# Storing the low parts of an encoder's weights in DRAM in the first half's steps and loading them in the second half's

**Profiler page.** The page is one execution under the profiler, slowest core; times in us unless marked ns, Lnnn a source line. Parts: engine busy times, 40 slices in busy tenths (PEclk is TensorE's granted clock), DMA queues, the critical chain, the costliest instruction groups (busy, mean ns, idle before and its releaser), DMA issues.

```text
span 3496.2 us, 39400 instructions
## 1 busy us (share of the span) xinstructions
PE 2922.7 (84%) x12376; PEld 2376.3 (68%) x12376; DVE 1652.1 (47%) x1726; ACT 934.1 (27%) x1487; POOL 2052.0 (59%) x1657
## 2 busy tenths in 40 slices
PE   9999999999989898999888997766676899646356
PEld 7878878788877676877777786655555677534235
DVE  0130111120216654122755225878796888685953
ACT  3242113242012242103142201221123333232332
POOL 6434226444176477766467854578776667685641
PEclk9999999999999999999999998888889999878678
DMA  5323334323354434346434345444436333221110
GB/s 165 97 86 97 109 137 135 100 82 97 107 157 135 123 94 127 120 141 185 117 97 126 118 138 187 129 134 130 122 118 199 122 125 108 85 80 52 43 48 18
DMA packets 323217, 401.06 MB, mean 115 GB/s; under 512 B 23921, under 2 KB 172401, under 8 KB 322546
## 3 DMA queue, kind: packets, MB, share of 16 engines
q1 hardware_dynamic: 283776, 324.08, 31.1%
q10 hardware_dynamic: 38258, 74.86, 5.9%
q0 software_dynamic: 1024, 0.07, 0.1%
HBM read 315.03 MB, written 83.89 MB: 114 GB/s over the span
## 4 chain that ended last, share of the span: by engine, by line
issue 36%; POOL 32%; PE 14%; DVE 9%; DMA 4%; ACT 2%; SPq 2%; POOLq 1%; ACTq 0%; DVEq 0%
POOL w_lo L489 16%; POOL pv L517 5%; PE ps L1031 5%; PE ps L1032 4%; PE ps L1033 4%; POOL pv L521 4%; POOL a_lo L489 2%; DMA vv<-qkv_scratch 1%; POOL ao L523 1%; POOL rl L603 1%; POOL strength L538 1%; POOL rows L593 1%; DVE prod L1275 1%; DVE ww L1522 1%; DVE cc L1500 1%
## 5 line engine op out<-in xcount | busy, mean ns | idle before, releaser
L489 POOL TENSOR_TENSOR w_lo<-raw,w_hi 128x512 fp32r<-128x512 f32 x792 | 1129.1, 1435 | 1103.2 <-ACT w_hi L701 1102.2
L701 ACT ACTIVATE w_hi<-raw 128x512 fp32r<-128x512 f32 x792 | 491.0, 629 | 1767.7 <-PE ps L1033 1410.0
L1031 PE MATMUL ps<-w_hi,a_hi 128*128 128x512 f32 x1568 | 638.6, 407 | 178.7 <-POOL w_lo L489 139.8
L1031 PE MATMUL ps<-a_hi,w_hi 128*128 128x512 f32 x1456 | 603.6, 415 | 178.3 <-POOL w_lo L489 88.2
L1032 PE MATMUL ps<-w_lo,a_hi 128*128 128x512 f32 x1568 | 632.0, 403 | 0.0
L1033 PE MATMUL ps<-w_hi,a_lo 128*128 128x512 f32 x1568 | 630.4, 402 | 0.0
L1032 PE MATMUL ps<-a_lo,w_hi 128*128 128x512 f32 x1456 | 590.1, 405 | 0.0
L1033 PE MATMUL ps<-a_hi,w_lo 128*128 128x512 f32 x1456 | 588.6, 404 | 0.0
L1031 PEld LDWEIGHTS ps<-w_hi,a_hi 128*128 128x128 f32 x1568 | 308.5, 197 | 259.5 <-POOL w_lo L489 154.9
L1031 PEld LDWEIGHTS ps<-a_hi,w_hi 128*128 128x128 f32 x1456 | 288.3, 198 | 256.8 <-POOL w_lo L489 104.4
L1033 PEld LDWEIGHTS ps<-w_hi,a_lo 128*128 128x128 f32 x1568 | 307.3, 196 | 66.2
(11 more groups left out here) (126 smaller groups left out, 3072.5 us busy)
## 6 DMA issues: line engine op xcount, KB each, us to landing
raw<-enc_w SPq DMA_DIRECT2D x560, 256.0 KB, 2.7
qkv_scratch<-stage ACTq DMA_DIRECT2D x192, 256.0 KB, 2.3
qk<-qkv_scratch SPq DMA_DIRECT2D x128, 256.0 KB, 4.9
raw<-xs SPq DMA_DIRECT2D x96, 256.0 KB, 2.8
vv<-qkv_scratch SPq DMA_DIRECT2D x64, 256.0 KB, 5.2
att_scratch<-ao SPq DMA_DIRECT2D x64, 256.0 KB, 3.3
raw<-wo SPq DMA_DIRECT2D x64, 256.0 KB, 4.8
at_in<-att_scratch ACTq DMA_DIRECT2D x16, 1024.0 KB, 8.5
```

The source lines that it names most:

```text
L489: pool.tensor_tensor(lo, raw[:, j, 0:width], hi.bitcast(F32), ALU.subtract)\
L701: act.activation(dst, raw[:, j, 0:width], ACT.Identity).then_inc(hi_done, 1)
L1031: pe.matmul(out, lh, rh, start=start, stop=False)
```

**Timings so far.**

| | before |
|---|---|
| time, median of 3 runs | 3499.68 us (3499.55 to 3509.2) |
| time of the profiled execution | 3499.21 us |
| its span | 3496.2 us |
| TensorE matmul busy | 2922.7 us (84%) |
| GpSimd busy | 2052.0 us (59%) |
| VectorE busy | 1652.1 us (47%) |
| ScalarE busy | 934.1 us (27%) |
| DMA moved | 401.06 MB, mean 115 GB/s |

**Reference program.**

```python
def enc(W1, b1, g, be, W2, b2):
    h = gelu(_ln(x @ W1.T + b1, g, be), approximate=False)    # x: 1024 x 2048, W1: 2048 x 2048
    return (h @ W2.T + b2).reshape(Bsz, N, D)                  # W2: 2048 x 2048, N = 4, D = 512
sr, si = enc(er_W1, ...), enc(ei_W1, ...)
q, k, v = s @ Wq.T + bq, s @ Wk.T + bk, s @ Wv.T + bv          # for r and i, 512 x 512 each
...  # attention over the 4 positions, Wo, int_W, phase mixing, meas_M, post_W, top layers
```

**Patch.** In steps 0 and 1 each weight's `w_lo`, once made, is also stored to a DRAM scratch `enc_lo` (SyncE issues the store; GpSimd waits for it before it writes the slot again). In steps 2 and 3 GpSimd makes low parts of x only; ScalarE issues a DMA from `enc_lo` into the slot of `w_lo` as soon as TensorE has released it, and TensorE waits for `hi_done` and that DMA. `raw` is refilled once ScalarE has read it. GpSimd's `value` calls in those steps are no longer placed between the subtractions. Loops of SyncE and GpSimd over steps and chunks are written out. The core of the diff:

```diff
@@ -67,6 +67,9 @@
 RAW_MIX0 = STEPS * RAW_STEP
 USE_MIX0 = STEPS * USE_STEP
 TAIL0 = HALVES * RAW_MIX
+LOWS_E0 = 2 * RAW_STEP
+LOWS_E1 = LOWS_E0 + 2 * KX
+USE_ROUNDS = USE_STEP // RING
...
+        enc_lo = nc.dram_tensor("enc_lo_scratch", [2, USE_STEP, P, 512], F32).ap()
...
+        lo_stored = [sem(f"lo_stored{j}") for j in range(RING)]
+        lo_loaded = [sem(f"lo_loaded{j}") for j in range(RING)]
...
@@ -241,6 +247,22 @@
                 sp.wait_ge(lo_done, chunk + 1)
                 sp.dma_start(raw[:, j, 0:cols_], src).then_inc(raw_loaded[j], 16)
+            def reload(chunk, j, src, lows, cols_=512):
+                sp.wait_ge(hi_done, chunk - (RING - 1))
+                sp.wait_ge(lo_done, lows)
+                sp.dma_start(raw[:, j, 0:cols_], src).then_inc(raw_loaded[j], 16)
+            def load_late(chunk, j, src, cols_=512):
+                sp.wait_ge(lo_done, chunk + (LOWS_E1 - RAW_MIX0 + 1))
+                sp.dma_start(raw[:, j, 0:cols_], src).then_inc(raw_loaded[j], 16)
+            def store_lo(t, chunk, use, j):
+                sp.wait_ge(lo_done, chunk + (RING + 1))
+                sp.dma_start(enc_lo[t, use], w_lo[:, j, :].bitcast(F32)).then_inc(lo_stored[j], 16)
...
+            QUADS = (USE_STEP - KX) // RING
+            def last_lows(t):
+                for j in range(RING):
+                    store_lo(t, (t + 1) * RAW_STEP - RING + j, USE_STEP - RING + j, j)
+            def first_start(t):
+                c0 = t * RAW_STEP
+                for q in range(KX // 2):
+                    for j in range(RING):
+                        k, c = 2 * q + j // 2, c0 + RING * q + j
+                        load(c, j, xs[0, k] if j % 2 == 0 else enc_w[t, k])
+                        if q and j % 2:
+                            store_lo(t, c - RING, k - 2, (k - 2) % RING)
+                        elif t and q == 0 and j == RING - 1:
+                            last_lows(t - 1)
+            def first_quads(t, first, last):
+                c0 = t * RAW_STEP + 2 * KX
+                for q in range(first, last):
+                    for j in range(RING):
+                        load(c0 + q * RING + j, j, enc_w[t, q * RING + (KX + j)])
+                        store_lo(t, c0 + q * RING + (j - RING), q * RING + (KX + j - RING), j)
+            def first_quad(t):
+                c0 = t * RAW_STEP + 2 * KX
+                for j in range(RING):
+                    load(c0 + j, j, enc_w[t, KX + j])
+                    if j % 2:
+                        k = KX - 2 + j // 2
+                        store_lo(t, t * RAW_STEP + 2 * k + 1, k, k % RING)
+            def first_step(t):
+                first_start(t)
+                first_quad(t)
+                first_quads(t, 1, QUADS)
             def step_start(c0, half, enc, first=0, last=KX // 2):
-                with sp.Fori(first, last) as q:
+                for q in range(first, last):
                     for j in range(RING):
                         k = q * 2 + j // 2
                         src = xs[half, k] if j % 2 == 0 else enc_w[enc, k]
-                        load(c0 + q * RING + j, j, src)
+                        reload(c0 + q * RING + j, j, src, RING + LOWS_E0 + KX * enc + q * 2 + (j // 2 - 1))
             def step_quads(c0, enc, first, last):
-                with sp.Fori(first, last) as q:
+                for q in range(first, last):
                     for j in range(RING):
-                        load(c0 + 2 * KX + q * RING + j, j, enc_w[enc, q * RING + (KX + j)])
-
-            QUADS = (USE_STEP - KX) // RING
-            with sp.Fori(0, 2) as t:
-                step_start(t * RAW_STEP, 0, t)
-                step_quads(t * RAW_STEP, t, 0, QUADS)
-
-            with sp.Fori(0, 2) as e:
+                        reload(c0 + 2 * KX + q * RING + j, j, enc_w[enc, q * RING + (KX + j)],
+                               RING + LOWS_E0 + KX * (enc + 1))
+            first_step(0)
+            first_step(1)
+            for e in range(2):
                 c0, i0, i1 = e * RAW_STEP + 2 * RAW_STEP, e * 2, e * 2 + 1
-                step_start(c0, 1, e, 0, 3)
+                if e == 0:
+                    for j in range(RING):
+                        load(c0 + j, j, xs[1, j // 2] if j % 2 == 0 else enc_w[0, j // 2])
+                    last_lows(1)
+                step_start(c0, 1, e, 1 - e, 3)
...
-                    load(RAW_MIX0 + TAIL0 + half * RAW_TAIL + 4 * q + j, j, src, width)
+                    load_late(RAW_MIX0 + TAIL0 + half * RAW_TAIL + 4 * q + j, j, src, width)
...
+            sp.wait_ge(hi_done, RAW_MIX0)
             mix_quads(0, 0, (0,))
...
                                base=0, pattern=[[-1, P]], channel_multiplier=1).then_inc(consts, 1)
-            def low(chunk, j, hi, lo, width=512):
+            def low(chunk, j, hi, lo, width=512, stored=None):
                 pool.wait_ge(hi_done, chunk + 1)
+                if stored is not None:
+                    pool.wait_ge(lo_stored[stored[0]], 16 * stored[1] + 16)
                 pool.tensor_tensor(lo, raw[:, j, 0:width], hi.bitcast(F32), ALU.subtract)\
                     .then_inc(lo_done, 1)
@@ -493,14 +560,22 @@
                 for j in range(RING):
                     low(chunk + j, j, w_hi[:, j, :], w_lo[:, j, :])
-            def step_start(c0):
+            def first_start(t):
+                c0 = t * RAW_STEP
                 for k in range(KX):
                     low(c0 + 2 * k, 2 * k % RING, a_hi[:, k, :], a_lo[:, k, :])
-                    low(c0 + (2 * k + 1), (2 * k + 1) % RING, w_hi[:, k % RING, :], w_lo[:, k % RING, :])
-
-            def step_quads(c0, first, last):
-                with pool.Fori(first, last) as q:
-                    lows(c0 + 2 * KX + q * RING)
+                    low(c0 + (2 * k + 1), (2 * k + 1) % RING, w_hi[:, k % RING, :], w_lo[:, k % RING, :],
+                        stored=(k % RING, t * USE_ROUNDS + k // RING))
+            def first_quads(t, first, last):
+                for q in range(first, last):
+                    for j in range(RING):
+                        low(t * RAW_STEP + 2 * KX + q * RING + j, j, w_hi[:, j, :], w_lo[:, j, :],
+                            stored=(j, q + (t * USE_ROUNDS + KX // RING)))
+            def x_lows(c0):
+                for k in range(KX):
+                    low(c0 + 2 * k, 2 * k % RING, a_hi[:, k, :], a_lo[:, k, :])
             def value(it, g, r, k=None):
...
-            with pool.Fori(0, 2) as t:
-                step_start(t * RAW_STEP)
-                step_quads(t * RAW_STEP, 0, QUADS)
+            for j in range(RING):
+                pool.sem_inc(lo_stored[j], 16)
+            for t in range(2):
+                first_start(t)
+                first_quads(t, 0, QUADS)
...
-                step_start(c0)
-                step_quads(c0, 0, 12)
-                for g in range(G):
-                    r = 0
-                    for q in range(12 + 4 * g, 16 + 4 * g):
-                        for j in range(RING):
-                            low(c0 + (2 * KX + q * RING + j), j, w_hi[:, j, :], w_lo[:, j, :])
-                            if q % 4 and j < 3 and r < 8:
-                                value(i0, g, r)
-                                r += 1
-                cq = c0 + (2 * KX + 28 * RING)
-                lows(cq)
-                values(i1, 0)
-                lows(cq + RING)
-                values(i1, 1)
-                for r in range(3):
-                    value(i1, 2, r)
-                lows(cq + 2 * RING)
-                for r in range(3, 8):
-                    value(i1, 2, r)
-                values(i1, 3)
+                x_lows(c0)
+                for it in (i0, i1):
+                    for g in range(G):
+                        values(it, g)
             pool.sem_inc(sup_step, 12)
...
-            def high(chunk, use, j, dst, width=512):
-
-                act.wait_ge(raw_loaded[j], chunk_loads(chunk, j))
+            def high(chunk, use, j, dst, width=512, lo=None):
                 if use is not None:
                     act.wait_ge(chunk_used, use + 1)
+                if lo is not None:
+                    src, slot = lo
+                    act.dma_start(w_lo[:, slot, 0:width].bitcast(F32), src).then_inc(lo_loaded[slot], 16)
+                act.wait_ge(raw_loaded[j], chunk_loads(chunk, j))
                 act.activation(dst, raw[:, j, 0:width], ACT.Identity).then_inc(hi_done, 1)
...
                 for k in range(first, last):
                     high(t * RAW_STEP + 2 * k, None, 2 * k % RING, a_hi[:, k, :])
-                    high(t * RAW_STEP + (2 * k + 1), t * USE_STEP + k, (2 * k + 1) % RING, w_hi[:, k % RING, :])
+                    high(t * RAW_STEP + (2 * k + 1), t * USE_STEP + k, (2 * k + 1) % RING, w_hi[:, k % RING, :],
+                         lo=lo_of(t, k, k % RING))
+            def lo_of(t, use, j):
+                return (enc_lo[t - 2, use], j) if t >= 2 else None
...
```

(58 more changed lines are left out.)

**Estimate beforehand.** The prediction took TensorE to set the encoder's pace, with GpSimd's late w_lo making it wait in the second half. It summed 3500 - 75 (waits) + 8 (first-half stalls) + 20 (late w_lo loads) = 3453 us, range 3415 to 3510.

**Outcome.** The kernel now needs 2.3% less time.

The changed kernel takes 3421.22 us, median of 4 runs (3415.56 to 3422.97); the kernel before took 3500.17 us beside it (4 runs, 3499.55 to 3509.2). The ratio is 0.9766, 95% interval 0.9746 to 0.9786: 79 us faster. The profiled execution spans 3421.1 us.

A forecast was written before the change was run, and what follows sets the result against it.

The forecast's parts named there:

- GpSimd alternating between subtractions and weighted sums made TensorE wait 75 us: Second half of the encoder: GpSimd makes low parts and weighted sums by turns; TensorE waits 75 us for w_lo, 29 waits.
- only TensorE's waits for w_lo lie on the path: Second half: of about 400 us of GpSimd's subtractions removed, only the 75 us of TensorE's waits shorten the kernel.
- 8 us of stalls in the first half for the stores: First half, 16 uses with x: three transfers fall in each 2.7 us; 8 us of stalls allowed.
- the DMA share: Encoder: forecast to rise from 0.36 to about 0.65 in the first half, from 0.49 to near 0.8 in the second.
- the ring of four slots: First half: a w_lo slot is rewritten 11 us later, a store lands in about 2.7 us, so its wait is hidden.
- 20 us of new waits in the second half: Second half: some w_lo loads come late behind bursts of qk loads at 4.9 us each; 20 us allowed.
- The strongest way to slower: Second half: w_lo loads as late as raw loads (15.8 us), 16 bursts cost 123 us, giving 3548 us; slower 0.17.
- The forecast of 47 us: Whole kernel: the predicted saving, 75 us of waits removed less 8 us and 20 us of new stalls.

**Why the prediction was right in direction and short in size.**

The main cause of the gain: GpSimd's 280 subtractions of 1.4 us in steps 2 and 3 stood on TensorE's path, and the change took them off it. With everything of the kernel before left in place and only these subtractions cut from 512 to 64 columns (0.4 us), steps 2 and 3 lost 60.9 us, where the change took 72.2 from them (5.2 of the 60.9, but 1.7 of the 72.2, are a shorter wait for VectorE's `hid`), and the kernel took 3435.57 us against 3495.74. The forecast, 3453 us, named the right engine and the right waits; the measured 3421.22 us lies 6 us above the lower end of its range, mainly because one term, TensorE's slower clock behind a wait, was missing from the sum.

- **That GpSimd alternating between subtractions and weighted sums made TensorE wait 75 us: right on the 75 us, too narrow on the reason.** The kernel before shows 74.1 us in steps 2 and 3, and a subtraction plus a weighted sum takes 3.6 us against TensorE's 2.7 us a chunk. But 22.4 us of the waits lie 60 to 195 us into a step, where no sums run; leaving the sums out kept 22.8 us there and saved 40.2 us in all. In that place SyncE issues nothing from 1104.0 to 1116.8 us, where its program waits for VectorE before the `qk` loads, and then four raw chunks come at once (the changed kernel has the same pause, to 1115.6 us). ScalarE copied four in 2.5 us; GpSimd then needed 12.0 us for six subtractions, 2.0 us each beside a busy VectorE, and TensorE stood until the first was through. Of that wait of 6.5 us, from 1123.0 to 1129.6 us, the first 3.0 had passed before the first copy began (late raw), and 3.5 went to the copy and the subtraction; the changed kernel waited 1.5 us there.
- **That only TensorE's waits for w_lo lie on the path: wrong in what they stood for.** The 75 us held two ways together, and the prediction did not name the second: the subtraction also held the slot of raw until it was done. With w_lo loaded by DMA but an unread subtraction put back on GpSimd and raw refilled only behind it, steps 2 and 3 were 44.7 us longer than after the change, so most of the 72.2 us hung on GpSimd's time reaching TensorE through raw. The 27.5 us that stayed off are what the direct wait was worth only as a net: new waits for the w_lo load are in it, and the unread subtraction took 1.2 us instead of 1.4. With GpSimd free and raw refilled one chunk (2.7 us) later, they were 25.3 us longer. How much of the 44.7 us is the earlier refill as such, and how much GpSimd's lateness on top, these two runs don't part: the delay of 2.7 us is an even one, GpSimd's runs from 1.3 us upwards. Nor does a run part the slower VectorE beside the subtractions, whose products SyncE awaits before the `qk` loads and so before the raw loads behind them.
- **The term of the sum that was missing: 24 us of TensorE's own busy time.** The prediction took 75 us off for 75 us of waits. But the same matmuls (2173 to 2176 a step) were busy 1013.9 us before and 989.9 after, because TensorE's clock falls behind a wait. The windows of the kernel before around a wait of 6.5 us:

```profile
1120.00:1124.00 4.00, 3.01 (x14) 2.16 (x12) 3.20 (x6) 0.00 (x0) 0.00 (x0) 1.00 0.81 218
1124.00:1128.00 4.00, 0.00 (x0) 0.00 (x0) 2.68 (x3) 1.95 (x4) 1.26 (x1) 0.73 0.57 203
1128.00:1132.00 4.00, 2.44 (x6) 1.97 (x7) 3.93 (x3) 0.56 (x1) 4.00 (x3) 0.50 0.23 67
1132.00:1136.00 4.00, 4.00 (x18) 3.28 (x17) 3.93 (x3) 0.63 (x1) 4.00 (x3) 0.92 0.49 134
```

  and of the kernel after at the same place:

```profile
1120.00:1124.00 4.00, 4.00 (x19) 3.19 (x17) 2.08 (x4) 0.00 (x0) 0.00 (x0) 1.00 0.91 240
1124.00:1128.00 4.00, 2.47 (x12) 1.86 (x11) 3.58 (x4) 2.52 (x4) 0.00 (x0) 1.00 0.81 266
1128.00:1132.00 4.00, 4.00 (x19) 3.20 (x18) 3.93 (x3) 0.63 (x1) 0.00 (x0) 1.00 1.00 352
```

  Before, the clock column goes to 0.50, the 1.2 GHz level, and 6 matmuls take 2.44 us (0.41 each); after, about 1.5 us of idle time leave it at 1.00, the 2.4 GHz level. The Trainium skill, "TensorE: Matmul & The Clock Gate", section "What's actually happening", has the same two levels, set by how busy the array has been; by that rule, the trace agrees. Shorter waits close together lower the clock too. In the kernel before, two waits of 1.61 and 1.95 us ended at 1297.8 and 1302.8 us:

```profile
1296.00:1302.00 6.00, 3.22 (x13) 2.18 (x12) 5.90 (x4) 1.26 (x2) 5.84 (x5) 1.00 0.17 44
1302.00:1308.00 6.00, 5.21 (x16) 4.15 (x17) 0.17 (x1) 0.58 (x1) 5.84 (x7) 0.72 0.31 89
```

  In the changed kernel one wait of 3.3 us left 0.56 in the window of 4 us in which it ended (1337 to 1341 us). Over the six kernels profiled (these two and the four variants), in steps 2 and 3, idle times of TensorE of 98.3, 82.0, 73.3, 66.5, 56.1 and 50.1 us go with busy times of 1013.9, 1002.7, 998.7, 998.8, 995.2 and 989.9 us. So removing 48.2 us of idle time took 72.2 us off, half as much again.
- **8 us of stalls in the first half for the stores: too much.** The two steps grew by 1.6 us, with the DMA share at 0.60 (0.65 was forecast). The wait for a store, 3.3 us to landing, was nearly hidden in the ring of four slots, as forecast: GpSimd waited for one twice, 4.2 us in all.
- **20 us of new waits in the second half: about right, elsewhere.** They came to 25.6 us. Of them 11.7 us are for the load of w_lo, but 11.3 of these fall in the first 60 us of a step, where chunks of x come too, and not behind the bursts of qk; the other 13.9 us are for the copy, that is for late raw. The longest, 5.0 us, ended at 1028.9 us, after ScalarE had also issued four stores of encoder results and a load of 1024 KB (1017.2 to 1020.5 us); that these held the w_lo load up is not shown. The DMA share, forecast near 0.8, was 0.69 and 0.67 in the two steps. The strongest way to slower, w_lo loads as late as raw loads (15.8 us), did not happen: the longest wait for one was 5.0 us. They land in 3.0 us (median), and ScalarE, which issues them, waited for scores of the attention only 5.8 us in these steps. But in its program each stands behind the copy of the chunk before, so late raw holds them up as well: one went out at 1116.3 us and the next only at 1125.2, after the copy that had waited 10.5 us for raw.

The sum by what was measured: 48.2 us of idle and 24.0 us of busy time less in steps 2 and 3, 1.6 us more in steps 0 and 1, 4.5 us less behind step 3, 75.1 us between the profiled executions (79 us between the medians). The forecast of 47 us was short by the clock (24.0 us) and by the 6.4 us of stalls that the stores did not cause, and long by the 5.6 us that the new waits took beyond the 20 allowed; the rest is the 4.5 us behind step 3, which are within its spread (1360.3 to 1369.9 us over all six kernels profiled), and small terms.

**What to carry to other kernels.**

When an engine that prepares operands is late, follow its result not only to the reader but also to the buffer it holds: the refill behind it can carry more of the delay than the direct wait. Cut the suspected operation to a few columns in place, as here, and one run tells about what its time costs, by all ways together. And add to a wait of TensorE the slower matmuls behind it where the granted clock falls: here 24.0 us of busy time went with 48.2 us of idle time.

**What was unexpected of the hardware.**

- The same 128x512 subtraction on GpSimd took 1.26 us at the least and 2.85 us at the most in steps 2 and 3 of the kernel before; its mean was 2.0 us in the six beside VectorE's products and their sums (VectorE busy 3.93 of 4.00 us; every other operation of it a product of two SBUF inputs). The Trainium skill, "GPSIMD Engine Reference", section "8. Key points", says that GpSimd shares its SBUF interfaces with VectorE and contends with instructions that have two SBUF inputs; the trace agrees. VectorE's busy time in steps 2 and 3 fell too, from 465.2 us to 435.3 with the subtractions gone and 429.2 with them short.
- A second stream of 256 KB per chunk made loads slower, and the page's median over the whole kernel (2.7 to 3.2 us) hides how much. For the raw loads of steps 2 and 3 alone the median was 2.8 us before (longest 7.7), at a DMA share of 0.43, and 4.2 us after (longest 8.9), at 0.68. With the stream and later refills it was 3.7 and 3.8 us (shares 0.65 and 0.63), without the stream and with short subtractions 2.7 us (0.44). TensorE nevertheless waited less in the changed kernel, whose slots of raw are refilled earlier.
